# Query latent's weights loaded first and split by VectorE and GpSimd; in the last pair of heads the sparse row is added by GpSimd and the ternary steps move by one slot

### What is the reference?

```python
qc = layernorm(x @ W_cq, q_norm_w, q_norm_b)                # query latent, 192 wide
q_nope, q_pe = split(qc @ W_q); k_pe, kv_nope = split(x @ W_ckv)
kvp = layernorm(kv_nope, kv_norm_w, kv_norm_b) @ W_kv       # k_nope, v
scores = [q_nope, rope(q_pe)] @ [k_nope, rope(k_pe)].T * scale   # 16 heads, causal
attn = softmax(scores) @ v + io       # io: sparse branch on the top 8 tokens, one vector per index head
y = _layernorm(x + attn.reshape(B, S, NH * VD) @ W_o)
# w in (W_up, W_gate, W_down):
scale = mean(|w|) + EPS;  wq = clip(round(w / scale), -1, 1) * scale
out = _layernorm(y + (silu(y @ wu.T) * (y @ wg.T)) @ wd.T)
```

### Which lines change?

In the prologue the weights of the query latent are the first load of SyncE's queue, quarters 0 and 2 of x go by ScalarE's queue and 1 and 3 by SyncE's. VectorE takes the high copy of these weights, GpSimd keeps the subtraction. TensorE's list has `qc` 4 and 5 ahead of `kpe` 0; GpSimd's list has the statistics of the query latent (`qrs` 0) ahead of the split of the key and value weights (`wkv`). In the last pair, `wtot` 0 goes from slot 3 to slot 2, straight behind `wabs` 1, `wtot` 2 goes from slot 0 of the last head to slot 7 of the head before, each ternary step comes one slot or half a slot earlier, and `rowadd` is GpSimd's, in slots 2 to 4 instead of 1 and 2.

```diff
                 if b == 0:
                     add(0, True, ("wld", 0, 0), ("wld", 0, 1))
                     add(1, True, ("wabs", 0, 0))
-                    add(2, True, ("wabs", 0, 1))
-                    add(3, True, ("wtot", 0, 0), ("wld", 0, 2), ("wabs", 0, 2))
-                    add(4, True, ("wabs", 0, 3), ("tern", 0, 0), ("wosp", 2, 0))
-                    slots[5].insert(0, ("tern", 0, 1))
-                    add(5, True, ("wtot", 0, 1), ("tern", 0, 2))
-                    slots[6].insert(0, ("tern", 0, 3))
-                    add(6, True, ("tern", 0, 4), ("wabs", 0, 4), ("wosp", 3, 0))
-                    slots[7].insert(0, ("tern", 0, 5))
-                    add(7, True, ("tern", 0, 6), ("wabs", 0, 5))
+                    add(2, True, ("wabs", 0, 1), ("wtot", 0, 0), ("wld", 0, 2))
+                    add(3, True, ("tern", 0, 0), ("wabs", 0, 2))
+                    add(4, True, ("wabs", 0, 3), ("tern", 0, 1), ("wosp", 2, 0))
+                    slots[5].insert(0, ("tern", 0, 2))
+                    add(5, True, ("wtot", 0, 1), ("tern", 0, 3))
+                    slots[6].insert(0, ("tern", 0, 4))
+                    add(6, True, ("tern", 0, 5), ("wabs", 0, 4), ("wosp", 3, 0))
+                    slots[7].insert(0, ("tern", 0, 6))
+                    add(7, True, ("tern", 0, 7), ("wabs", 0, 5), ("wtot", 0, 2))
                 else:
-                    slots[0].insert(0, ("tern", 0, 7))
-                    add(0, True, ("wtot", 0, 2))
-                    add(1, True, ("rowadd", 0, 0), ("rowadd", 0, 1), ("tern", 0, 8))
-                    add(2, True, ("rowadd", 0, 2), ("rowadd", 0, 3))
-                    add(2, True, ("tern", 0, 9))
-                    add(3, True, ("tern", 0, 10))
-                    add(4, True, ("tern", 0, 11))
+                    add(0, True, ("tern", 0, 8))
+                    add(1, True, ("tern", 0, 9))
+                    add(2, True, ("rowadd", 0, 0), ("tern", 0, 10))
+                    add(3, True, ("rowadd", 0, 1), ("rowadd", 0, 2), ("tern", 0, 11))
+                    add(4, True, ("rowadd", 0, 3))
...
-        PRO_PE = (each("qc", 0, 1, 2, 3) + each("kpe", 0) + each("qc", 4, 5, 6, 7) + each("kv", 0, 1) + each("qm", 0, 1) +
+        PRO_PE = (each("qc", 0, 1, 2, 3, 4, 5) + each("kpe", 0) + each("qc", 6, 7) + each("kv", 0, 1) + each("qm", 0, 1) +
...
-        PRO_POOL = (each("wkp", 0) + each("wkv", 0) + each("qrs", 0) + each("wqpl", 0) + each("rks", 0) + each("qrs", 1) +
+        PRO_POOL = (each("wkp", 0) + each("qrs", 0) + each("wkv", 0) + each("wqpl", 0) + each("rks", 0) + each("qrs", 1) +
...
-            for c in (0, 2):
+            sp.dma_start(r_cq, W_cqg.rearrange("(k p) n -> p k n", p=128)).then_inc(ld_cq, 16)
+            for c in (1, 3):
                 sp.dma_start(KX[:, :, quarter(c)], xT.rearrange("(k p) n -> p k n", p=128)[:, :, quarter(c)]).then_inc(ld_xt[c], 16)
-                if c == 0:
-                    sp.dma_start(r_cq, W_cqg.rearrange("(k p) n -> p k n", p=128)).then_inc(ld_cq, 16)
...
-            gp.wait_ge(ld_cq, 16)
-            gp.tensor_copy(Wcqh[:, :, :], r_cq).then_inc(cq_hi, 1)
             gp.wait_ge(cq_hi, 1)
             gp.tensor_tensor(Wcql[:, :, :], r_cq, Wcqh[:, :, :].bitcast(F32), ALU.subtract).then_inc(cq_ready, 1)
...
+                    if kind == "rowadd":
+                        gp.wait_ge(done["rwt"], 1)
+                        gp.wait_ge(done["wo"], count("wo", NH - 2, c))
+                        a = acc[:, 2 * c:2 * c + 2, :]
+                        rb = row[:, :].rearrange("p (a n) -> p a n", a=1).to_broadcast([128, 2, D])
+                        gp.tensor_tensor(a, a, rb, ALU.add).then_inc(row_added, 1)
...
-            for c in (1, 3):
+            for c in (0, 2):
                 act.dma_start(KX[:, :, quarter(c)], xT.rearrange("(k p) n -> p k n", p=128)[:, :, quarter(c)]).then_inc(ld_xt[c], 16)
...
-                    if kind == "rowadd":
-                        dve.wait_ge(done["rwt"], 1)
-                        dve.wait_ge(done["wo"], count("wo", NH - 2, c))
-                        a = acc[:, 2 * c:2 * c + 2, :]
-                        rb = row[:, :].rearrange("p (a n) -> p a n", a=1).to_broadcast([128, 2, D])
-                        dve.tensor_tensor(a, a, rb, ALU.add).then_inc(row_added, 1)
...
+            dve.wait_ge(ld_cq, 16)
+            dve.tensor_copy(Wcqh[:, :, :], r_cq).then_inc(cq_hi, 1)
             run(placed(PRO_DVE), 0)
```

### What does the profiler show before the change?

One profiled execution on the slowest core, in us unless ns is written; L12 is line 12 of the kernel. 1 busy time (PEld: TensorE's weight loads), 2 busy tenths in 40 slices (PEclk: granted clock), 3 DMA queues, 4 the chain that ended last, 5 costly groups with the idle time before them and its releaser, 6 DMA issues.

```text
span 683.9 us, 14087 instructions
## 1 busy us (share of the span) xinstructions
PE 645.7 (94%) x4456; PEld 582.5 (85%) x4456; DVE 474.8 (69%) x1291; ACT 400.3 (59%) x934; POOL 371.9 (54%) x331
## 2 busy tenths in 40 slices
PE   8899989999999999999999999999999999889895
PEld 5788987898889988898889888988899888779895
DVE  4877367565766667666856586658666667897996
ACT  4884346744764475646664757456744767445552
POOL 7873368463844473456627472738454715431564
PEclk9999999999999999999999999999999999999998
DMA  7307142410451046103610342114510482000001
GB/s 233 115 2 176 41 93 50 114 56 16 109 132 54 0 99 154 54 0 92 146 46 23 92 101 60 54 46 92 115 54 0 108 240 75 10 1 1 1 17 47
DMA packets 23551, 49.85 MB, mean 73 GB/s; under 512 B 3168, under 2 KB 16352, under 8 KB 21600
## 3 DMA queue, kind: packets, MB, share of 16 engines
q1 hardware_dynamic: 22144, 47.82, 27.3%
q10 hardware_dynamic: 1376, 1.64, 0.7%
HBM read 16.94 MB, written 1.05 MB: 26 GB/s over the span
## 4 chain that ended last, share of the span: by engine, by line
PE 55%; DVE 14%; ACT 13%; issue 11%; POOL 4%; DMA 1%; DVEq 0%; ACTq 0%; POOLq 0%; SPq 0%
PE J L840 9%; PE J L842 9%; PE J L841 9%; PE J L873 4%; ACT Pb L1157 4%; DVE PTl L1298 4%; ACT kvraw L1252 3%; PE SC L860 3%; DVE SC L1367 3%; PE SC L862 3%; PE SC L861 3%; PE SC L864 3%; PE SC L863 3%; POOL rstd L711 3%; ACT PTh L1140 2%
## 5 line engine op out<-in xcount | busy, mean ns | idle before, releaser
L1298 DVE TENSOR_TENSOR PTl<-J,PTh 128x512 fp32r<-128x512 f32 (+1 forms) x192 | 102.8, 553 | 67.4 <-ACT PTh L1140 66.4
L1157 ACT ACTIVATE Pb<-SC,nm 128x128 f32<-128x128 f32 (+7 forms) x128 | 94.9, 741 | 54.8 <-DVE nm L1367 54.3
L1367 DVE CUSTOM_DVE_ANT_0 SC<-SC,mask 128x128 f32<-128x128 f32 (+7 forms) x128 | 97.1, 759 | 21.2 <-PE SC L864 20.0
L873 PE MATMUL J<-ident,Pb 128*128 128x128 f32 x576 | 88.9, 280 | 6.4 <-ACT Pb L1157 5.1
L840 PE MATMUL J<-PTh,Vh 128*128 128x256 f32 x320 | 88.7, 277 | 6.4 <-DVE PTl L1298 6.3
L1140 ACT ACTIVATE PTh<-J 128x512 fp32r<-128x512 f32 (+1 forms) x192 | 88.1, 492 | 8.3 <-PE J L873 7.6
L841 PE MATMUL J<-PTl,Vh 128*128 128x256 f32 x320 | 89.5, 280 | 0.0
L842 PE MATMUL J<-PTh,Vl 128*128 128x256 f32 x320 | 89.5, 280 | 0.0
L873 PEld LDWEIGHTS J<-ident,Pb 128*128 128x128 f32 x576 | 64.3, 141 | 15.4 <-ACT Pb L1157 6.8
L840 PEld LDWEIGHTS J<-PTh,Vh 128*128 128x128 f32 x320 | 60.2, 188 | 13.9 <-DVE PTl L1298 12.8
L860 PE MATMUL SC<-KNh,QNh 128*128 128x128 f32 (+2 forms) x192 | 69.3, 361 | 0.1
(11 more groups left out here) (305 smaller groups left out, 1886.5 us busy)
## 6 DMA issues: line engine op xcount, KB each, us to landing
KK<-RK SPq DMA_DIRECT2D x30, 512.0 KB, 6.3
QS<-RQh SPq DMA_DIRECT2D x15, 256.0 KB, 7.5
QS<-RQl SPq DMA_DIRECT2D x15, 256.0 KB, 6.5
KX<-KX SPq DMA_DIRECT2D x14, 256.0 KB, 2.3
QX<-QX SPq DMA_DIRECT2D x14, 256.0 KB, 2.4
r_kv<-in_W_ckv SPq DMA_DIRECT2D x7, 384.0 KB, 3.5
r_o<-in_W_o SPq DMA_DIRECT2D x18, 128.0 KB, 2.1
r_qn<-in_W_qT SPq DMA_DIRECT2D x16, 128.0 KB, 2.1
```

Source lines behind the costliest of these rows:

```text
L873: last = pe.transpose(o[:, tile(j - 4 * c)], Pb[i % 2][:, tile(j)], ident[:, :])
L1157: act.activation(Pb[i % 2][:, w], SC[i % 2][:, s], ACT.Exp, bias=nm[:, i % 2:i % 2 + 1], scale=-1.0, accum_out=sm[:, b, i:i + 1]).then_inc ...
L1298: dve.tensor_tensor(o, i, h.bitcast(F32), ALU.subtract).then_inc(done[kind], 1)
L1367: dve.tensor_tensor_reduce(out=SC[i % 2][:, s], in0=SC[i % 2][:, s], in1=mask[:, 128 * (7 - i):S], scale=-SCALE, scalar=HIGH, op0=ALU.add, ...
```

### How fast was the old version?

| what | value |
|---|---|
| profiled execution, its own time | 685.76 us |
| its span | 683.9 us |
| TensorE busy | 645.7 us, 94% |
| VectorE busy | 474.8 us, 69% |
| ScalarE busy | 400.3 us, 59% |
| GpSimd busy | 371.9 us, 54% |
| mean granted clock of TensorE | 0.992 |
| window 553 to 566 us: TensorE, ScalarE busy | 12.31, 10.03 us |
| window 600 to 606 us: TensorE, VectorE busy | 4.21, 5.96 us |

### What happened to the run time?

The kernel now needs 0.86% more time.

The changed kernel takes 692.82 us, the median of five runs (691.91 to 694.41), against 686.48 us before. The ratio is 1.0086, with a 95% interval of 1.0067 to 1.0106: slower by 5.9 us (686.48 x 0.0086), 4.6 to 7.3 us. The profiled execution took 692.82 us with a span of 691.0 us (before: 685.76 and 683.9 us).

The account below looks back on a forecast made before the run. The prediction took TensorE, 94% busy over the span, to bound both places. It summed 686.5 + 0 (prologue) + 4.0 (first totals' matmul) - 1.2 (row additions) = 689.3 us, range 685.8 to 692.0.

Parts of the forecast that it names:

- First totals' matmul: Last pair: `wtot` 0 ahead of slot 3's scores makes TensorE stand about 5 us, about 1 us returns; 4.0 us slower.
- Third weight's totals' matmul: Boundary to the last head: `wtot` 2 moved to slot 7; the prediction has no term or size for it.
- Row additions on GpSimd: Last head: VectorE sheds four row additions, TensorE's waits behind them shrink; gain of 1.2 us, not 2.4, for late comparisons.
- Prologue: Start of the kernel: TensorE starts about 1 us earlier, then waits about as long at `kv`; 0, within 0.8 us.
- The strongest way to the other side: 586 to 612 us: VectorE limits, catches up the 4 us, prologue keeps 1 us; about 684 us, no chance given.

### Why was the prediction wrong?

The prediction was 689.3 us, slower by 2.8 us; the measured loss is 5.9 us. The main cause is that two totals' matmuls of the MLP weights were put ahead of work that TensorE could have done, directly behind ScalarE's sums that they need. TensorE stands 4.82 us at the first and 3.29 us at the second. Moved alone in the kernel before, the first costs 4.1 us (691.27 us, ratio 1.006 [1.004, 1.008]) and the second 2.7 us (690.05 us, ratio 1.004 [1.0022, 1.0059]). The sum of the prediction left the second out, and it had the row additions as a gain of 1.2 us where they cost 2.5 us.

- **First totals' matmul, predicted to cost 4 us: right in mechanism, and near in size.** The prediction read that the scores of slot 3 start at 564.36 us and the needed sum begins at 568.13 us, and concluded a wait of about 5 us, of which about 1 us comes back. The wait was 4.82 us, the price 4.1 us. Part of that price is the lower clock behind the wait (0.50 in 569 to 573 us), for which the sum had no term. TensorE's matmuls keep the order of its list, so nothing slips past the waiting one. The Trainium skill, TensorE: Matmul & The Clock Gate, part 2, says that only weight loads are pulled ahead and that matmuls stay in program order; this case's trace agrees, as no matmul is in 566 to 569 us of the changed kernel.
- **Third weight's totals' matmul: missing from the sum.** This is one of the two steps that failed. The prediction doesn't mention this move and so put it at nothing, without a look at what its matmul waits for. The sum of absolute values stands on ScalarE behind the exp of slot 7 and two copies and is done about 3.3 us after TensorE has run out of work ahead of it. Some of it returns, because later waits of 0.88 and 1.45 us vanish; 2.7 us are left.
- **Row additions on GpSimd, predicted to gain 1.2 us: wrong sign.** This is the other step that failed, and by 3.7 us the larger one. Moved alone they cost 2.5 us (689.12 us, ratio 1.0036 [1.0021, 1.005]). The prediction expected TensorE's waits of 0.82 and 1.61 us behind VectorE's additions to shrink. In the changed kernel the first vanished, the second grew to 2.19 us and one of 1.26 us came up, 3.45 us in place of 2.43. GpSimd's comparisons come late between its additions, VectorE waits 0.94 and 1.29 us for them, and a ternary step that starts just behind the start of an addition takes 1.77 us instead of 0.74. The prediction had the late comparisons and put them too low; the slowing of VectorE's own step it didn't have. These waits show about 1 us; what makes up the rest of the 2.5 us stays open. With the additions moved alone TensorE's waits in these slots hardly grew (2.57 us against 2.43), while its busy time rose by 4.4 us at a lower clock. The Trainium skill, SBUF — State Buffer, section on the two separate sides, says that an instruction of VectorE with two SBUF inputs and one of GpSimd that reads SBUF lock a port pair against each other, so that the later one blocks until the other is done. Here the trace agrees for GpSimd's additions: the ternary step ends 0.55 us after the addition ends. For its comparisons, which read SBUF too, it agrees only in part: a ternary step that started 0.7 to 1.2 us into one took 0.74 to 0.75 us, as it does alone.
- **Prologue, predicted at 0 within 0.8 us: the positions were right, the price was not.** TensorE waits 1.32 us for the split of the key and value weights, and the matmul at 21.64 us before stands at 21.58. Yet with only the prologue changed the kernel is 2.5 us faster (684.92 us, ratio 0.9963 [0.995, 0.9976]). What differs is the granted clock, 0.9931 on average over its runs against 0.9889. The missing share of the clock is 0.0069 against 0.0111 of the span; the difference of 0.0042 times 684 us is an estimate of 2.9 us, as much as the gain. But the profiles of the two kernels have nearly the same span (683.6 and 683.9 us), and the one run of the kernel before that had a clock of 0.994 beside it took 687.92 us where this kernel's two took 684.4, so the clock is not shown to be the whole cause. Three more warm-up matmuls in the kernel before gave 1.6 us (ratio 0.9977 [0.9956, 0.9998]) and the same clock, 0.9931, with no earlier start. What raises the clock stays open.
- **The strongest way to the other side, that VectorE limits the stretch from 586 to 612 us and catches the delay up: fell.** With the first totals' matmul moved alone, TensorE has the later waits of 0.87 and 1.45 us as before, so the delay passed through whole.

The sum was too low by 2.7 us at the third weight's totals' matmul and by 3.7 us at the row additions. The 2.5 us that the prologue gained unforeseen hides a part of that: with the prologue at 0, as predicted, the miss would have been some 6 us (3.1 + 2.5) and not 3.1.

The four parts measured alone multiply to 1.006 x 1.004 x 1.0036 x 0.9963 = 1.0099, which lies within the interval of the whole change, 1.0086 [1.0067, 1.0106]. So nothing asks for a large price or gain of the moved ternary steps; they weren't tried by themselves, and the intervals of the parts leave room for 2 us either way. In the changed kernel's trace they show as one small wait: a ternary step of 1.10 us at 587.94 us stands ahead of the split that TensorE waits 0.74 us for at 590.12 us, a wait that the kernel before doesn't have. Put back together in the changed kernel, the two totals' matmuls give 3.7 us (688.94 us, ratio to before 1.0032 [1.0012, 1.0053]) and not their 6.8 us. Part of the difference is in the trace: the ternary steps that had to follow them crowd one slot, and TensorE waits 1.93 us at the second weight's totals.

### What carries over to other kernels?

A tiny step in an in-order list is priced by the time at which its input is ready on the other engine's list, and each moved one must be looked up; a 2-column matmul cost 4.1 us here because it stood directly behind its producer. Put such a step as late as its first user allows, with independent work between it and what it waits for. Before work is handed to an engine that is idle on average, look at what it has to deliver in that slot, and at which instructions of its neighbour will overlap the new one.

### What did the runs show of the hardware?

- A ternary step of VectorE (two SBUF inputs, 128x512) took 0.74 to 0.75 us alone and 1.76 to 1.78 us when it started 0.06 to 0.07 us behind the start of GpSimd's addition of the same size (itself 1.27 to 1.29 us). Beside a one-input comparison of GpSimd (1.56 us) it depended on the place: started 0.7 to 1.2 us into the comparison it took 0.74 to 0.75 us (at 578.27, 583.91, 589.02 and 606.35 us in the kernel before), started 0.06 to 0.13 us behind the comparison's start it took 1.10 us (587.94 us in the changed kernel) and 1.17 us (579.84 us in the changed kernel with both totals' matmuls put back).
- The other way round, GpSimd's instruction is the longer one: an addition that started while a ternary step ran took 1.73 us (605.52 us in the changed kernel, behind the step at 605.35), a comparison 2.00 us instead of 1.56 (585.83 us, behind the step at 585.65).
- TensorE's clock was at its lower level (1.2 GHz) after the waits of 4.82 and 3.29 us in each trace that has them, and the work after it paid: 0.50 in 569 to 573 us after the wait of 4.82 us. In the changed kernel it was 0.65 in 596 to 600 us after that of 3.29 us (from, to, length, busy PE, PEld, DVE, ACT, POOL, PEclk, DMA share, GB/s):

```profile
596.00:600.00 4.00, 3.50 (x19) 3.53 (x20) 2.52 (x10) 1.56 (x5) 2.22 (x2) 0.65 0.00 0
```

- Such stretches also come and go with no change in the code. The profile of before has 0.61 in 569 to 573 us after a wait of 0.39 us; that of the kernel with only the prologue changed has 1.00 in the same window after the same wait. A wait of about 2.2 us in the last head has 0.57 behind it with the additions moved alone and 1.00 in the changed kernel. The mean granted clock of single runs of the kernel before lies between 0.981 and 0.995. Two profiled executions can therefore differ by a microsecond or two for this alone (an estimate: 4 us at 0.61 lose 1.6 us of full-speed work), and the change of the prologue, whose profile has the matmuls from 15 us on within a microsecond of their old places up to 40 us, was still worth 2.5 us over its runs.
